# An earlier turn of the maxima, and another engine for the output copy, in a gated attention and experts kernel

## The diff under test

In each step the turn of the next step's maxima moves on TensorE from the end of the step to its middle, ahead of the weighing, and its place in the order of PSUM banks and ScalarE's copy of it move along, ahead of the last two exponentials. The copy of the weighed output moves from ScalarE to VectorE, behind the reduction of the step's second pair of heads.

```diff
@@ b_names
                 names += [("x", s, 2), ("x", s, 3)]
                 names += [FRONT_BETWEEN[s]] if s in FRONT_BETWEEN and not last else []
+                names += [("m", s)] if not (last and s + 1 >= STEPS) else []
                 names += [("x", s, 0), ("x", s, 1)]
-                names += [("m", s)] if not (last and s + 1 >= STEPS) else []
@@ TensorE
-        def pe_after(pe, b, par, s, first, last):
+        def pe_next_max(pe, b, par, s, last):
 
             if not (last and s + 1 >= STEPS):
                 mb, mpar, ms = later(b, par, s, 1)
                 pe_b_wait(pe, b, ("m", s))
                 pe.wait_ge(max_lo, mb * STEPS + ms + 1)
                 pe_turn_max(pe, b_slot(b, ("m", s)), mpar, ms)
+
+        def pe_after(pe, b, par, s, first, last):
+
             if s == 1 and not last:
...
                 pe_rows(pe, b, par, s, 0, last)
                 pe_between(pe, b, par, s, first, last)
+                pe_next_max(pe, b, par, s, last)
                 if s > 0:
                     pe_weigh(pe, b, par, s - 1)
@@ VectorE
+        def dve_copy_out(dve, b, r):
+
+            dve.wait_ge(weighed, b * STEPS + 2 * r + 2)
+            nc.vector.tensor_copy(o_sb[:, r % 2, :], bank_o).then_inc(o_copied, 1)
...
                     dve_max(dve, ab, a_s, 1, a_slot(b, ("s", s, 1)))
+                if s == 0 and not first:
+                    dve_copy_out(dve, b - 1, 3)
+                if s in (2, 4, 6):
+                    dve_copy_out(dve, b, s // 2 - 1)
@@ ScalarE
-        def act_copy_out(act, b, r):
...
+                if not (last and s + 1 >= STEPS):
+                    act_copy_max(act, (s + 1) % STEPS, b_slot(b, ("m", s)), b_at(b, ("m", s)))
                 act_exp(act, b, s, 0)
                 act_exp(act, b, s, 1)
-                if not (last and s + 1 >= STEPS):
-                    act_copy_max(act, (s + 1) % STEPS, b_slot(b, ("m", s)), b_at(b, ("m", s)))
-                if s == 0 and not first:
-                    act_copy_out(act, b - 1, 3)
-                if s in (2, 4, 6):
-                    act_copy_out(act, b, s // 2 - 1)
```

More of the change, by code:

```diff
@@ L1358, in _ @@
                 act.nop().then_inc(out_copied, 1)
-                act_copy_out(act, NB - 1, 3)
                 chunks(act, act_chunk)
@@ L1369, in _ @@
                 dve_route(dve, 0, 5)
+                dve_copy_out(dve, NB - 1, 3)
                 dve_norm_out(dve, NB - 1, 3, bank_turn, tail_ready, tail_free, 0)
```

## What the kernel has to compute

```python
q, k, v = heads(x @ Wq + bq), heads(x @ Wk + bk), heads(x @ Wv + bv)
att = where(causal, einsum('bhqd,bhkd->bhqk', q, k) * scale, -inf)
y = softmax(att) @ v
qc, kc, vc = heads(x @ Wcq + bcq), heads(ctx @ Wck + bck), heads(ctx @ Wcv + bcv)
y = y + softmax(qc @ kc^T * scale) @ vc
x = x + tanh(g_xattn) * (merge(y) @ Wp + bp)
# then: x = x + tanh(g_ffn) * experts(layernorm(x)), 8 experts, the best 2 of each token
```

## Baseline

| | |
|---|---|
| time, median of 3 (lowest to highest) | 468.78 us (467.74 to 469.02) |
| profiled execution: time, span | 465.74 us, 464.0 us |
| busy: TensorE, VectorE, ScalarE, GpSimd | 88%, 68%, 56%, 52% |
| chain that ended last: TensorE, ScalarE, VectorE, GpSimd | 75%, 10%, 3%, 3% |
| ScalarE in that chain: exponentials (line 1013), copy of the turned maxima (line 1036) | 4%, 4% |
| VectorE's maxima of an odd step's pair of heads (line 908), of an even step's (line 905) | 1223 ns, 957 ns, 64 times each |

### One profiled run, no edit

How to read it: one execution, slowest core, us unless ns; L and a number is a source line. 1 busy time by engine, 2 the same in 40 slices (tenths; PEclk the granted TensorE clock), 3 DMA queues, 4 the chain that set the end, 5 groups by cost and what they waited for, 6 DMA issues and landing times.

```text
span 464.0 us, 11335 instructions
## 1 busy us (share of the span) xinstructions
PE 407.0 (88%) x3376; PEld 275.2 (59%) x3376; DVE 317.6 (68%) x574; ACT 261.8 (56%) x551; POOL 241.5 (52%) x470
## 2 busy tenths in 40 slices
PE   2399889889899898898898887788999999999996
PEld 1255556556556555565565545466777777777774
DVE  7765766666756757666666764497977787696654
ACT  2036676675766676676776647344444445444442
POOL 4715546446455553664464456154655656565553
PEclk9999999999999999999999979799999999999999
DMA  5621514315126025124142100000000000000000
GB/s 140 198 77 51 180 41 134 96 44 192 37 62 203 5 81 180 40 92 134 40 144 82 36 0 2 1 1 0 1 1 24 0 1 6 17 0 1 23 1 23
DMA packets 22432, 27.74 MB, mean 60 GB/s; under 512 B 2944, under 2 KB 16768, under 8 KB 22400
## 3 DMA queue, kind: packets, MB, share of 16 engines
q1 hardware_dynamic: 22400, 27.35, 18.9%
HBM read 17.90 MB, written 9.44 MB: 59 GB/s over the span
## 4 chain that ended last, share of the span: by engine, by line
PE 75%; ACT 10%; issue 8%; DVE 3%; POOL 3%; ACTq 1%; DMA 1%; DVEq 0%; POOLq 0%
PE psum L358 18%; PE psum L735 13%; PE psum L671 11%; PE psum L336 10%; ACT probs L1013 4%; PE psum L773 4%; ACT qshift L1036 4%; PE psum L660 3%; PE psum L378 2%; PE psum L653 2%; PE psum L713 2%; PE psum L779 2%; PE psum L654 2%; PE psum L716 1%; PE psum L756 1%
## 5 line engine op out<-in xcount | busy, mean ns | idle before, releaser
L1013 ACT ACTIVATE probs<-psum 128x384 f32<-128x384 f32 (+1 forms) x256 | 125.4, 542 | 80.2 <-PE psum L670 53.3
L617 POOL TENSOR_TENSOR y_lo<-y,y_hi 128x512 fp32r<-128x512 f32 x63 | 82.0, 1302 | 67.8 <-ACT y_hi L577 66.4
L908 DVE TENSOR_REDUCE rowmax<-psum 128x4 f32<-128x1024 f32 x64 | 78.1, 1223 | 27.2 <-PE psum L654 26.9
L905 DVE TENSOR_REDUCE rowmax<-psum 128x6 f32<-128x768 f32 x64 | 61.3, 957 | 50.2 <-PE psum L660 49.7
L671 PE MATMUL psum<-qshift,kstack 32*128 32x256 f32 x384 | 64.8, 354 | 26.3 <-ACT qshift L1036 25.1
L584 ACT ACTIVATE silu<-psum 128x512 f32<-128x512 f32 x64 | 38.2, 598 | 70.4 <-PE psum L358 70.0
L671 PEld LDWEIGHTS psum<-qshift,kstack 32*128 32x128 f32 x384 | 37.1, 186 | 59.9 <-ACT qshift L1036 35.0
L526 DVE TENSOR_TENSOR gated<-silu,psum 128x512 f32<-128x512 f32 x64 | 43.9, 686 | 32.8 <-PE psum L358 29.9
L1154 POOL TENSOR_SCALAR_AFFINE_SELECT probs<-probs 128x256 f32<-128x256 f32 x128 | 49.7, 406 | 30.8 <-ACT probs L1013 30.1
L735 PE MATMUL psum<-probs,vext 128*32 128x256 f32 (+1 forms) x1024 | 64.0, 369 | 1.3 <-POOL probs L1154 1.1
L1140 POOL CAST mpad<-rowmax 128x8 fp32r<-128x8 f32 x64 | 12.7, 198 | 90.2 <-DVE rowmax L908 47.2
(11 more groups left out here) (126 smaller groups left out, 748.6 us busy)
## 6 DMA issues: line engine op xcount, KB each, us to landing
parts<-part SPq DMA_DIRECT2D x32, 256.0 KB, 2.2
qstack<-parts SPq DMA_DIRECT2D x48, 128.0 KB, 2.7
kstack<-parts SPq DMA_DIRECT2D x48, 128.0 KB, 2.7
w_stage<-w12t SPq DMA_DIRECT2D x8, 384.0 KB, 3.3
x_all<-x SPq DMA_DIRECT2D x1, 896.0 KB, 6.4
out<-x_all SPq DMA_DIRECT2D x3, 256.0 KB, 2.5
ctxT<-ctx_in SPq DMA_DIRECT2D x8, 64.0 KB, 2.2
out<-x_all SPq DMA_DIRECT2D x2, 128.0 KB, 1.9
```

The costliest lines, as they stand in the source:

```text
L617: nc.gpsimd.tensor_tensor(y_lo[:, e % 2, k, :], y[:, e % 2, k, :], y_hi[:, e % 2, k, :].bitcast(F32), ALU.subtract).then_inc(y_split, 1)
L905: op = nc.vector.tensor_reduce(rowmax[:, s % 4, heads, 0:3], slot[:, :, 0:3 * P].rearrange("p j (c k) -> p j c k", k=P), AX_X, ALU.max)
L908: op = nc.vector.tensor_reduce(rowmax[:, s % 4, heads, 0::3], slot.rearrange("p j (t k) -> p j t k", k=T), AX_X, ALU.max)
L1013: nc.scalar.activation(probs[:, GH * (s % 2) + j, 0:width], b_slot(b, name)[:, 0:width], ACT.Exp, scale=SCALE).then_inc(b_free, 1)
```

## A guess before measuring

The attention half was taken as bound by a loop through three engines (VectorE's reductions, GpSimd, TensorE's turn, ScalarE's copy). Losses less give-backs: net about 0.85 us a batch, eight batches, 7 us; 475.5 us, range 468.5 to 482.

## Timing with the edit

New time over old: 1.073, so slower.

The changed kernel is slower: 513.01 us in the median of its runs (499.2 to 522.77) against 467.95 us before (462.5 to 470.06); the ratio of the undisturbed runs is 1.073, 95% interval 1.066 to 1.080. The profiled execution of the changed kernel, at 511.92 us, is not among those that the ratio uses: the mean granted clock of TensorE was 0.87 in it, 0.90 to 0.92 in those.

A forecast was written before the change was run, and what follows sets the result against it.

The forecast's parts named there:

- the chain: After a masked step: maxima split 1.87 us after VectorE's last reduction begins, weighing at 2.5 not 1.64; 0.85 us lost.
- The boundaries at which a masked step begins without projections: Reduction ends at 192.64; with 0.7 us for GpSimd and the turn, weighing at about 194.0, as now: even.
- what the other boundaries give back: Four boundaries with projections or values hide the chain; two or three give back 0.2 to 0.5 us of ScalarE's wait.
- a constant clock: Attention half: not stated in the forecast, whose terms all came from rows at a granted clock of 1.00.
- the copy on VectorE: Output copy behind the same last reduction: should end sooner than the turn and cost nothing of its own.

## Looking back

### Why the prediction was wrong

The forecast was a slower kernel, at 475.5 us and 482 at most; measured were 513.0 us in the median and a ratio of 1.073, against 467.95 us before.

**The main cause.** TensorE now has to turn the next step's maxima before it may weigh, at a time at which they have only just been formed. It stands for 1.05 to 1.3 us in steps 5 and 7 of a batch, and in the first six batches, 0.2 to 1.4 us after the end of each such stand, its granted clock falls from 2.4 to 1.2 GHz, for 3.4 us behind step 5 and 6.8 us behind step 7. A batch of the attention half took 37.6 us in place of 32.56 at a mean clock of 0.86 in place of 1.00. With the stands filled by repeats of one product whose result is overwritten, and the maxima as late as in the changed kernel (the turn 1.92 us after the reduction began, against 1.93), the clock stayed at 1.00 from 49 us of the span to the last batch, a batch took 34.4 us and the whole kernel 482.6. So about 3.2 of the 5.05 us lost in a batch of the profiled execution are the clock, and 1.8 are the order of the work. By the ratios the changed kernel loses some 34 us, and with the stands filled some 15. With the turn moved alone and the output copy left on ScalarE the kernel took 521.7 us; with the copy moved alone 472.4.

**Right: the chain.** The forecast let the split maxima come 1.87 us after VectorE's last reduction begins, and the weighing 2.5 us after it. Measured were 1.88 and 207.64 - 205.06 = 2.58. At full clock, in the kernel with the stands filled, the weighing of step 5 came 193.91 - 189.62 = 4.29 us after that of step 4, where it was 182.49 - 179.08 = 3.41 before: 0.88 lost for a forecast of 0.85. Step 7 lost 0.77 and step 1 lost 0.28 (forecast 0.85 and 0.25). The boundaries at which a masked step begins without projections (steps 6 and 0) were forecast as even, and came out at -0.12 and +0.06 us. The sum written for them, the reduction's end at 192.64 plus 0.7 us for GpSimd and the turn, makes 193.3 and not the 194.0 that it states: with the stands filled it took 0.76 us from the end of that reduction to the start of the turn and 1.24 us to the weighing (204.72, 205.48 and 205.96 at the start of a batch).

**Mis-sized: what the other boundaries give back.** The forecast let ScalarE's wait, 0.5 to 0.6 us, come back in part at two or three of the boundaries that projections fill, about 1.1 us a batch. Before, TensorE had such a wait at six boundaries of a batch, but of those filled with projections or values only at steps 1 and 4. In the kernel with the stands filled the five boundaries that lost little or nothing (all but steps 1, 5 and 7) gave back 0.1 us in all: between -0.14 and +0.16 us each, and step 4 lost 0.16. At the start of step 6 the scores now wait for the bank that VectorE's last reduction frees (0.28 us ahead of the scores, the reduction ending at 196.55 and the scores starting at 196.60). The reduction ends 2.64 us after the weighing of step 5 begins, as it did before (185.13 after 182.49); there TensorE waited until 185.29 for ScalarE, and that wait had covered this one. So the order alone costs 1.8 us a batch at full clock and not 0.85.

**The step that failed: a constant clock.** Every term was taken from rows at a granted clock of 1.00 and added up as though the clock were given. The trace before shows no low clock in the batches, with stands of 0.62 and 0.56 us; it also shows the clock at 0.50 from 271 to 278 and from 291 to 298 us, near the end of the attention half, so that it could fall was to be seen. In effect the forecast put one stand of over 1 us in the middle of a step in place of shorter ones at the boundaries, and priced it by its length alone. The price, 0.85 us twice a batch, was right at full clock, and the clock then took 3.2 us a batch on top of it.

The Trainium skill says in "TensorE: Matmul & The Clock Gate", section "What's actually happening", that a hardware block sets the clock "based on how busy the PE has been recently". The traces here agree in part: the repeats produced nothing that the kernel uses, and with them the clock of the batches stayed at 1.00. But the busy time of the profile alone does not account for the clock: with the turn moved alone and the weighing issued ahead of it, TensorE was busy for 27.30 of 27.31 us, from 268 to 295 us, at a clock of 0.50.

**Right: the copy on VectorE** was forecast to end before the turn and to cost nothing of its own. In the changed kernel it begins at 206.15 and ends at 206.84, before the split maxima at 206.94. By itself, with the turn at its old place, it costs 0.65 us a batch, and the kernel took 472.4 us.

### What to carry to other kernels

Moving a consumer earlier on the busiest engine is paid for by the chain that feeds it: count from the last work that the engine itself gives to that chain, here 1.9 us through VectorE and GpSimd, and look at how much independent work is left in between. Two short stands that become one longer one can be dearer than their sum, because the granted clock of TensorE may follow; in a kernel that TensorE bounds, read the clock beside each new wait, and put useful work (here the weighing) into the gap first: with the copy left on ScalarE that order took 477.7 us where the turn first took 521.7, though it too gained nothing on the 468 us of the kernel before.

### What the runs showed of the hardware

- In the changed kernel stands of 1.05 to 1.3 us, with TensorE otherwise busy, were followed by the clock's fall to 0.50 in each of six batches; stands of 0.62 and 0.56 us (before) and of 0.52 and 0.39 us (stands filled) were not, at 1.00 throughout the same stretches. The length of the single stand does not decide it alone: with the turn moved and the copy left on ScalarE the clock fell 2.4 us after a stand of 0.63 us, and a stand of 1.34 us was followed by 8.5 us at full clock. What decides it, no run here tells.
- The clock came back while TensorE was still slower for it and busy without a break: 3.7 us after the end of the stand of step 5, 8.1 us after that of step 7.
- A PSUM bank of 128x512 took VectorE 0.69 us to copy and ScalarE 0.62.
